# Eight stages in one kernel: the division of the 16-head attentions a batch later, and GpSimd held back around the mixture of eight

### What is the reference?

```python
# stages 0 and 6: attention with 16 heads of 8, per batch
scores = jnp.einsum('bhqd,bhkd->bhqk', Q, K) / math.sqrt(HD)
attn = jax.nn.softmax(scores, axis=-1)
out = jnp.einsum('bhqk,bhkd->bhqd', attn, V)
x = x + jnp.tanh(g) * (out.transpose(0, 2, 1, 3).reshape(b, sq, H) @ Wo + bo)

# stage 5: mixture of eight experts, two for each token
scores = jax.nn.softmax(xt @ gate_w.T, axis=-1)
top_vals, idx = jax.lax.top_k(scores, 2)
xs = xt[:, None, :] * weights[:, :, None]
for e in range(8):
    mask = (idx == e).astype(x.dtype)
    h = jax.nn.silu(jnp.einsum('tkd,hd->tkh', xs, w1[e]) + b1[e])
    x2 = jnp.einsum('tkh,dh->tkd', h, w2[e]) + b2[e]
    x3 = jnp.einsum('tkd,hd->tkh', xs, w3[e]) + b3[e]
    y = y + jnp.sum(x2 * x3 * mask[:, :, None], axis=1)
z = jax.nn.silu(xt @ sw1.T) * (xt @ sw2.T) @ sw3.T
x = x + jnp.tanh(g) * (y + z)
```

### What was edited?

In the attentions VectorE's loop divides batch b - 3 instead of b - 2, with waits for the copy and the update of earlier batches; TensorE's loop turns the maxima and computes the next scores right after the turned scores, and the output work comes behind them; its fill-in products (`keep_warm`) are placed anew; ScalarE takes both exponentials of a batch before the copies. In the mixture of eight GpSimd waits with the rests of the weights until the routing is done and with the late keys until `x` is updated, two of the key products come later, and the last product goes to another bank.

```diff
@@ gpsimd
+            pool.wait_ge(m_comb, 4)
             for e in range(4):
                 expert_rest(e)
...
+            pool.wait_ge(x_updated, x_count(5, 1))
             late_keys(1)
@@ tensor, attn
                     turned_scores(b)
                     if b == 0 and inst == 0:
                         q_rows_of(0, 1, range(3, 4))
+                    if b + 1 < B:
+                        turn_tops(b + 1)
+                    if b + 2 < B:
+                        scores(b + 2)
+                    else:
+                        keep_warm(5, bank[score_bank(b + 2, 0)])
+                    if b == 0 and inst == 0:
+                        pe.wait_ge(a_q_raw, 8)
+                        attn_v(0, 0, bank[7])
                     if b == 1 and inst == 0:
...
                         turn_o(b - 2)
-                    if b == 2 or b < 2 and inst == 1:
-                        keep_warm((2, 2, 1)[b], bank[6])
-                    if b + 1 < B:
-                        turn_tops(b + 1)
-                    if b + 2 < B:
-                        scores(b + 2)
-                    else:
-                        keep_warm(5, bank[score_bank(b + 2, 0)])
+                    if b < 4:
+                        pe.wait_ge(a_taken, tb + b + 2)
+                        keep_warm(((4, 2, 3, 2), (7, 4, 3, 2))[inst][b], bank[6])
                     if b >= 1:
                         probs_v(b - 1)
-                    elif inst == 0:
-                        pe.wait_ge(a_q_raw, 8)
-                        attn_v(0, 0, bank[7])
-                    else:
-                        keep_warm(4, bank[7])
@@ tensor, mixture of eight
-            for n in range(4, 8):
-                k1_rows(n)
+            k1_rows(4)
+            k1_rows(5)
...
+                    if k == 1:
+                        k1_rows(6)
+                        k1_rows(7)
...
             def late(e, c):
                 pe.wait_ge(e_h, 2 * e + c + 1)
-                if (e, c) != (0, 0):
+                if (e, c) == (7, 1):
+                    pe.wait_ge(e_xs, 16)
+                elif (e, c) != (0, 0):
                     pe.wait_ge(e_v, 2 * e + c)
-                mm(bank[6][:, :], ring[:, e % 4, 2 * P:3 * P], wb[:, c, :], start=True, stop=True)\
-                    .then_inc(e_x2, 1)
+                mm(bank[4 if (e, c) == (7, 1) else 6][:, :], ring[:, e % 4, 2 * P:3 * P], wb[:, c, :],
+                   start=True, stop=True).then_inc(e_x2, 1)
...
             norm_stats(i6, 0)
+            pe.wait_ge(e_v, 16)
             attn_v(1, 0, bank[4])
@@ scalar, attn
                 def copy_back(b):
                     act.wait_ge(a_back, tb + b + 1)
                     if b + 1 < B:
+                        act.wait_ge(a_turned, tb + b + 2)
+                    if B > b + 1 >= 5:
                         act.wait_ge(a_norm, tb + b + 2)
...
                     exp(b, 0)
                     if b == 0:
                         beside_first()
+                    exp(b, 1)
+                    if b == 0:
+                        beside_second()
                     if b == 1 and inst == 0:
                         v_token_major(0, 1, bank[7])
+                    if b == 1:
+                        q_round_out(inst, 1, 3)
                     if b >= 3:
                         copy_back(b - 3)
                     if b >= 4:
                         batch_update(b - 4)
-                    exp(b, 1)
-                    if b == 0:
-                        beside_second()
-                    if b == 1:
-                        q_round_out(inst, 1, 3)
                     if b >= 1:
                         copy_o(b - 1)
@@ vector, attn
                     if tb + b > 0:
                         dve.wait_ge(a_norm, tb + b)
+                    if 1 <= b < 5:
+                        dve.wait_ge(a_ofm, tb + b)
+                    if 2 <= b < 5:
+                        dve.wait_ge(update_ready, u_count(A_STAGE[inst]) + b - 1)
                     v.reciprocal(o_inv[:, :], o[:, :, 1, 0]).then_inc(a_inv, 1)
...
-                    if b >= 2:
-                        divide(b - 2)
+                    if b >= 3:
+                        divide(b - 3)
                     if b + 1 < B:
                         take_tops(b + 1)
...
+                divide(B - 3)
                 divide(B - 2)
@@ vector, mixture of eight
-                v.scalar_tensor_tensor(wc[:, c, :], bank[6][:, :], col(B2 + e), sq[:, c, :],
+                v.scalar_tensor_tensor(wc[:, c, :], bank[4 if k == 15 else 6][:, :], col(B2 + e), sq[:, c, :],
                                        ALU.add, ALU.mult).then_inc(e_v, 1)
```

### Where does the old version spend its time?

How to read it: one execution, slowest core, us unless ns; L and a number is a source line. 1 busy time by engine, 2 the same in 40 slices (tenths; PEclk the granted TensorE clock), 3 DMA queues, 4 the chain that set the end, 5 groups by cost and what they waited for, 6 DMA issues and landing times.

```text
span 550.5 us, 10063 instructions
## 1 busy us (share of the span) xinstructions
PE 523.2 (95%) x3533; PEld 384.6 (70%) x3533; DVE 367.8 (67%) x700; ACT 352.9 (64%) x695; POOL 269.1 (49%) x251
## 2 busy tenths in 40 slices
PE   8998999999999989998889998999999999999997
PEld 5467767875647877776635555578787888888885
DVE  4899467567626467787675676797286666666665
ACT  3686767565664468888655755667666666666663
POOL 7299674860051000111025888200245888888884
PEclk9999999999999999999999999999999999999999
DMA  8400001710000000000000102000103656666641
GB/s 241 186 3 3 1 35 24 178 45 14 1 0 2 0 1 2 1 2 2 1 0 15 30 15 73 0 2 3 36 15 100 178 167 193 173 174 184 169 129 39
DMA packets 14849, 33.53 MB, mean 61 GB/s; under 512 B 2912, under 2 KB 8432, under 8 KB 14672
## 3 DMA queue, kind: packets, MB, share of 16 engines
q1 hardware_dynamic: 14800, 32.89, 20.9%
HBM read 32.03 MB, written 0.85 MB: 60 GB/s over the span
## 4 chain that ended last, share of the span: by engine, by line
PE 72%; DVE 12%; issue 7%; ACT 6%; POOL 2%; DMA 1%; SPq 0%; ACTq 0%; DVEq 0%; POOLq 0%
PE bank L997 9%; PE bank L998 9%; PE bank L999 9%; PE bank L855 3%; PE bank L701 3%; ACT wa L1603 3%; PE bank L707 3%; PE bank L1393 2%; PE bank L744 2%; PE bank L1267 2%; PE bank L1281 2%; PE bank L1256 2%; PE bank L1224 2%; DVE top_wide L1955 1%; PE bank L835 1%
## 5 line engine op out<-in xcount | busy, mean ns | idle before, releaser
L547 POOL TENSOR_TENSOR h_lo<-wc,h_hi 128x512 fp32r<-128x512 f32 x54 | 70.2, 1303 | 13.8 <-ACT h_hi L1663 13.5
L2193 DVE TENSOR_TENSOR wb<-arena,bank 128x512 f32<-128x512 f32 x64 | 44.0, 688 | 34.3 <-PE bank L999 34.2
L997 PE MATMUL bank<-xn_hi,w_hi 128*128 128x512 f32 x168 | 66.0, 393 | 0.9 <-DVE xn_lo L2204 0.5
L999 PE MATMUL bank<-xn_hi,w_lo 128*128 128x512 f32 x168 | 65.6, 390 | 0.0
L998 PE MATMUL bank<-xn_lo,w_hi 128*128 128x512 f32 x168 | 65.5, 390 | 0.0
L1663 ACT ACTIVATE h_hi<-wc 128x512 fp32r<-128x512 f32 x54 | 34.0, 632 | 37.9 <-DVE wc L2201 28.2
L539 POOL TENSOR_TENSOR w_lo<-ring,w_hi 128x384 fp32r<-128x384 f32 x42 | 42.6, 1016 | 7.4 <-ACT w_hi L1509 7.4
L547 POOL TENSOR_TENSOR h_lo<-arena,h_hi 128x512 fp32r<-128x512 f32 x26 | 33.7, 1296 | 21.2 <-ACT h_hi L1663 21.2
L645 POOL TENSOR_TENSOR x<-x,upd 128x128 f32 x7 | 5.6, 794 | 78.7 <-ACT upd L1519 78.7
L1955 DVE TENSOR_REDUCE top_wide<-bank 128x8 f32<-128x1024 f32 x32 | 37.6, 1217 | 1.3 <-PE bank L803 1.3
L1656 ACT ACTIVATE bank<-bank 128x512 f32<-128x512 f32 x64 | 37.2, 581 | 1.6 <-PE bank L999 1.6
(11 more groups left out here) (375 smaller groups left out, 1374.3 us busy)
## 6 DMA issues: line engine op xcount, KB each, us to landing
arena<-comb_rows SPq DMA_DIRECT2D x64, 256.0 KB, 4.1
ring<-in_experts SPq DMA_DIRECT2D x42, 192.0 KB, 2.4
ring<-in_experts SPq DMA_DIRECT2D x8, 256.0 KB, 3.2
mats<-in_mats SPq DMA_DIRECT2D x1, 1472.0 KB, 10.5
mats<-in_mats SPq DMA_DIRECT2D x1, 832.0 KB, 6.7
mats<-in_mats SPq DMA_DIRECT2D x2, 320.0 KB, 8.3
x<-in_x_t SPq DMA_DIRECT2D x1, 512.0 KB, 4.5
context<-in_ctx_t SPq DMA_DIRECT2D x1, 512.0 KB, 4.9
```

Of the source, the lines that this page charges most:

```text
L547: nc.gpsimd.tensor_tensor(h_lo[:, v % 3, :], hidden_of(v), h_hi[:, v % 3, :].bitcast(f32), ALU.subtract).then_inc(m_h_lo, 1)
L997: mm(out, w, x_, start=start, stop=False)
L999: return mm(out, w_rest, x_, start=False, stop=stop)
L2193: v.tensor_tensor(wb[:, c, :], pair_w[:, slot, c * HALF:c * HALF + HALF], bank[up][:, :], ALU.mult)\
```

### How fast was the old version?

| what | before |
|---|---|
| time, median of three runs | 561.69 us |
| the three runs | 553.74, 563.4, 561.69 us |
| the profiled execution, time and span | 552.33 us, 550.5 us |
| TensorE busy | 523.2 us (95%) |
| VectorE busy | 367.8 us (67%) |
| ScalarE busy | 352.9 us (64%) |
| GpSimd busy | 269.1 us (49%) |
| chain that ended last | TensorE 72%, VectorE 12%, issue 7%, ScalarE 6%, GpSimd 2% |

### Faster or slower?

Slower: a run takes 1.3% more time than it did.

The changed kernel takes 563.42 us (median of 12 runs, 560.45 to 578.37) against 555.12 us of the kernel before, timed again beside it (12 runs, 553.47 to 567.44). The ratio is 1.0126, with a 95% interval of 1.0082 to 1.017: it is slower by 1.3%, where 0.7% faster was forecast. The ratio is taken over the executions of each kernel that lie within 1.5% of its fastest, so it is not that of the two medians. Runs of every kernel here spread over some ten microseconds, because TensorE's clock drops to half for parts of an execution: the twelve executions of the changed kernel have mean granted clocks from 0.993 (560.45 us) down to 0.953 (578.37 us). The profiled execution is the fastest of the twelve; seven others lie near 563.4 us at a clock of 0.987 or 0.988.

What follows compares the result with a forecast made beforehand. VectorE was taken to set the attentions' batch period, 3.82 us. Savings of 2.2 (its wait), 1.0 (tails) and 0.7 us (mixture of eight, late keys included) made about -4 us, 0.7%: 557 us, likeliest 547 to 562.

Steps and rivals of the forecast that it cites:

- VectorE runs through once the division is a batch later: Both 16-head attentions: VectorE's 0.37 us wait for the transposed output disappears in three periods of each, saving 2.2 us.
- VectorE's 3.45 us: Both 16-head attentions: forecast batch period with VectorE no longer waiting for the transposed output, about 3.45 us instead of 3.82.
- the strongest way to a slower kernel: Attentions: fill-in products and output work make TensorE arrive last; some twelve batches take 0.4 us longer each, 566 us.
- Exponentials in a row give 0.5 us in each tail: Attention tails: copy and update no longer separate the last two exponentials; at most 0.73 us, say 0.5 each, 1 for two.
- -1.2 us was forecast without the late keys: Mixture of eight: held weight rests give about 0.4 us twice; the other bank removes VectorE's 0.40 us wait.
- The held late keys cost 0.5 us: Behind the mixture of eight: late keys, started later, meet the norm and first query rows, adding 0.5 us.

### Why was the prediction wrong?

**The main cause.** In the new order of the attention loops TensorE comes late to the turned scores (the scores that it computes anew, shifted by the maxima): from the third batch to the seventh they start 2.43 to 3.00 us behind the addition of the maxima that they need, where it was 1.15 to 1.17 us. At a full clock this makes each attention 2.7 to 2.8 us longer from its first turned scores to the norm behind it: 41.70 us instead of 38.92 in the first and 41.43 instead of 38.71 in the second, by the change without its held late keys (GpSimd's work on the keys of the second attention, which the change starts later). Some 1.9 us of each arise in the four periods up to the fifth batch, 0.35 in the three behind it and 0.5 in the tail. With the loops put back and the new mixture of eight kept, the second attention took 43.03 us from its first scores, as in the kernel before (43.04), against 45.75 with the new loops. The held late keys add 2.0 us at the head of the second attention and, in the profiled executions, 2.6 us of half clock behind it. The mixture of eight pays back 1.2 us without the held keys and 1.7 with them. With the first turned scores starting 0.3 us earlier in that execution, these make up nearly all of the 8.2 us by which the span grew.

**"VectorE runs through once the division is a batch later": this step failed.** The forecast took the 0.37 us that VectorE waited for the transposed output, three times in each attention, as a gain of 2.2 us. That wait did go, but the three periods in question became no shorter: 11.82 us together, before 11.48. TensorE's program was reordered too, and the sum has no term for what each of its pieces waits for. The second half of the next scores needs the bank that the first exponential of the batch reads. Formerly the output work filled that exponential's 1.02 us; now the scores stand there first, TensorE waits, and the output work and the probabilities come behind it, ahead of the next turned scores. In the undisturbed batches the period went from 3.82 to 4.12 us, and VectorE's wait moved to the addition of the maxima, where it is 0.5 to 0.9 us. With the second half of the scores moved behind the output work, the batch took 3.84 us, with division and exponentials left as the change has them. VectorE's 3.45 us was not reached even there, since TensorE then has no idle time left and needs 3.84.

**TensorE in the first four batches: seen as a risk, put at nothing in the sum.** The forecast named a TensorE that arrives last, by fill-in products and by output work ahead of the probabilities, as the strongest way to a slower kernel, with 566 us; that was the mechanism. The largest part of the loss lies where the forecast expected no change, in the four periods up to the fifth batch: 4.50, 5.28, 4.42 and 4.30 us, before 3.61, 4.68, 4.71 and 3.54. Fill-in products of 0.61 to 1.06 us stand in each of them, besides the new order. How much of the 1.96 us is theirs stays open. They are not simply waste: without them the kernel took 564.61 us, and in its profiled execution the clock fell in both attentions.

**"Exponentials in a row give 0.5 us in each tail": this step failed too.** From the last turned scores to the last probabilities the first attention took 65.89 - 61.06 = 4.83 us, before 63.51 - 59.07 = 4.44: 0.4 us more instead of 0.5 less. Ahead of the last probabilities TensorE now waits 0.55 us for ScalarE's update, and its fill-in products stand ahead of the output work. The copy and update left one path and joined another.

**The mixture of eight: right.** -1.2 us was forecast without the late keys, by undisturbed rounding (0.48 us measured, formerly 0.91) and the other bank for the last product (its 0.40 us wait is gone); -1.2 was measured. The Trainium skill, "SBUF — State Buffer", section "Who interferes with whom", says that a VectorE instruction with two SBUF inputs contends with a GpSimd instruction that reads SBUF, and that `tensor_scalar` can do so in a 2-port mode. The durations agree: beside GpSimd's work these subtractions and roundings take up to 1.63 and 0.91 us, without it 0.69 and 0.48. Which port mode ran, no trace shows.

**"The held late keys cost 0.5 us": the term was mis-sized, and the clock missed.** The six query operations ahead of the second attention went from 3.67 to 5.73 us. The first scores wait for them, so all of it counted: TensorE's idle time grew from 0.75 to 2.82 us. Some 0.5 us came back at the end of the mixture of eight, which is that much shorter with the keys held (70.45 us, against 70.92). Behind the idle time the granted clock fell to 0.50, its lower level, twice within 11 us. The held keys alone, in the kernel of before, did the same: 3.10 us idle, a fallen clock, and a time of 563.19 us (ratio 1.0122, 1.0068 to 1.0177). The Trainium skill, "TensorE: Matmul & The Clock Gate", section "What's actually happening", has a table with two levels, 1.2 GHz for an idle and 2.4 GHz for a busy TensorE. The windows at 0.50 and 1.00 agree with the levels; but with the loops put back the clock was also low, 0.54 on average, over 26 us in which TensorE shows as busy for 25.0, and there the measurement decides.

**The base.** The forecast of 557 us starts from 561.69 us, the median of three executions. Twelve put the kernel before at 555.12 us, so that a gain of 4 us would have meant 551.

**What stays open.** The times don't add up as the spans do: the loops without the held keys (1.0117) and the held keys without the loops (1.0122) each come close to both together (1.0126). The clock also falls in executions where neither is at work. The recorded mean clocks say how often it stays near full: of 24 executions of the kernel before, timed beside the experiments, 9 are at 0.997 and 13 between 0.958 and 0.976; of 12 of the changed kernel none is above 0.993, and with the late keys not held four lie from 0.984 to 1.000. Where it fell in the executions that were not profiled, and why it falls with TensorE busy, stays open. Filling the idle time kept the clock up at the head of the second attention, but it fell 30 us later in that execution.

### What carries over to other kernels?

When a wait is taken from one engine, follow the order of the others once around the loop: which piece waits for whom, and what filled that wait before. Work put between a wait and its end hides the wait; moved behind it, the same work lengthens the ring, here by 0.3 us in a steady batch, and its price in the batches that fill the pipeline can be larger: 1.9 of the 2.7 us lay there. Compare the starts of one operation over all batches, not one steady period alone.

Work held back from one contended stretch lands in another; look there for a chain with nothing beside it. The query rows had nothing to hide 2 us behind, and in the profiled executions the clock that fell behind an idle TensorE cost 2.6 us more.

### What did the runs show of the hardware?

The granted clock of this one core fell in stretches of very different kind: after 2.82 and 3.10 us of idle TensorE, but also at 40 to 66 us of an execution with TensorE busy for 25.0 of those 26 us (mean clock 0.54; in the 11 us ahead, at a full clock, it was busy for 10.49), and at 386 to 388 us of another with no idle time in the window. In the first of these it cost as much as the whole change under study: the norm behind the first attention starts at 78.32 us, in the kernel before at 69.97. With the same loops as before, a batch there went from 3.82 us to 5.7 (59.05 - 53.31 us between two probabilities). A profile at full clock is therefore worth more here than a median of a few runs, and kernels that differ by a per cent are compared by stretches, or by whole spans, at the same clock.

A fill-in product of 128 columns in f32 takes about 0.22 us (ten records for five products, in 1.12 us at a full clock), so that 20 of them, over 4 us, could not fit into an idle time of 2.82.
